# A graph network on one core: closing the last sums, and where a tree of counts is added

## The diff under test

The last copy of the sums waits for one more step of `summed`, which the closing matmuls of zeros now raise, and returns without clearing. TensorE closes the sums right behind the last counts, with no wait for clearing. In the epilogue VectorE's tree is spread otherwise: the first halving stands behind the eviction of block 10, the second behind the last eviction, the third between the first and second softplus chunk, and the fourth behind the third chunk. The last two additions stay where they were, behind the update of block 6.

```diff
-            def empty(t, r):                       # ScalarE
+            def empty(t, r, last=False):
...
-                act.wait_ge(summed, t + 2 + AHEAD)
+                act.wait_ge(summed, t + 2 + AHEAD + last)
                 act.copy(AGG[:, bass.ds(b, 1), :].rearrange("p o d -> p (o d)"), psA[:, :]).then_inc(copied, 1)
+                if last:
+                    return
                 act.wait_ge(copied, t + 1)
                 act.copy(psA[:, :], zerof[:, :]).then_inc(flushed[r], 1)
...
-            empty(NT, NT % 2)
+            empty(NT, NT % 2, last=True)
...
-            def empty(t, r):                       # VectorE
+            def empty(t, r, last=False):
...
-                dve.wait_ge(summed, t + 2 + AHEAD)
+                dve.wait_ge(summed, t + 2 + AHEAD + last)
...
+                if last:
+                    return
                 dve.wait_ge(counts_copied, t + 1)
                 dve.memset(psN[:, 0, :], 0.0)
                 dve.memset(psN[:, 1, 0:HALF - D], 0.0).then_inc(counts_flushed[r], 1)
...
-            empty(NT, NT % 2)
+            empty(NT, NT % 2, last=True)
...
-            pe.wait_ge(flushed[NT % 2], NT // 2 + 1)
-            pe.wait_ge(counts_flushed[NT % 2], NT // 2 + 1)
-            open_sums(False, True)
+            open_sums(False, True).then_inc(summed, 1)
...
             for b in range(SB):
                 if on_vector(b):
                     dve.wait_ge(agg_turned, b - b % 2 + 2)
                     dve.tensor_copy(pairs[:, b // 2, :, b % 2, :],
                                     bank[4 + b % 4][:, :].rearrange("p (s w) -> p s w", s=8)).then_inc(agg_in[1], 1)
+                if b == 10:
+                    dve.wait_ge(loops, SB)
+                    halve(tree[:, 0:5, :], narrow(0, 5), narrow(10, 15))
...
-            dve.wait_ge(loops, SB)
-            halve(tree[:, 0:5, :], narrow(0, 5), narrow(10, 15))
+            chain.link(halve(tree[:, 5:10, :], narrow(5, 10), narrow(15, 20)))
             soften(0)
-            chain.link(halve(tree[:, 5:10, :], narrow(5, 10), narrow(15, 20)))
+            chain.link(halve(tree[:, 0:5, :], tree[:, 0:5, :], tree[:, 5:10, :]))
             soften(1)
             soften(2)
+            chain.link(halve(tree[:, 0:2, :], tree[:, 0:2, :], tree[:, 2:4, :]))
             dve.wait_ge(x_in, 32)
             for b in CHUNKS[0]:
                 last = update(b)
             chain.link(last)
             variances(0)
-            chain.link(halve(tree[:, 0:5, :], tree[:, 0:5, :], tree[:, 5:10, :]))
             update(5)
             scales(0)
-            chain.link(halve(tree[:, 0:2, :], tree[:, 0:2, :], tree[:, 2:4, :]))
             update(6)
             chain.link(halve(tree[:, 0, :], tree[:, 0, :], tree[:, 1, :]))
             halve(dsum[:, 0:CUT], tree[:, 0, :], tree[:, 4, :]).then_inc(sum_dve, 1)
```

More of the change, by code:

```diff
@@ L1532, in _, with halve, narrow @@
             chain = Chain(dve, v_chain)
+            def halve(to, left, right):
+                return dve.tensor_tensor(to, left, right, ALU.add)
+            def narrow(b0, b1):
+                return AT[:, b0:b1, 0:CUT]
             for b in range(SB):
```

## What the kernel has to compute

```python
h = relu(layernorm(x)); x = x + L0(h, src, dst, ...)     # agg = segment_sum(x_ij, idx_i)
h = relu(layernorm(x)); x = x + L1(h, src, dst)
def gcn_conv(x, W, b, src, dst, n):
    h = x @ W.T
    s = concatenate([src, arange(n)]); d = concatenate([dst, arange(n)])
    deg = zeros(n).at[d].add(1.0)
    dinv = where(deg > 0, deg ** -0.5, 0.0)
    return segment_sum(h[s] * (dinv[s] * dinv[d])[:, None], d, n) + b
```

## Where the time went without the edit

| | us |
|---|---|
| median of 3 runs (lowest, highest) | 740.53 (740.1, 741.89) |
| the profiled execution's own time | 740.11 |
| its span | 738.2 |
| busy: TensorE matmul, VectorE, ScalarE, GpSimd | 646.0, 586.5, 502.6, 434.0 |

### Profiler output for the unedited kernel

How to read it: one execution, slowest core, us unless ns; L and a number is a source line. 1 busy time by engine, 2 the same in 40 slices (tenths; PEclk the granted TensorE clock), 3 DMA queues, 4 the chain that set the end, 5 groups by cost and what they waited for, 6 DMA issues and landing times. The chain is left out here.

```text
span 738.2 us, 17421 instructions
## 1 busy us (share of the span) xinstructions
PE 646.0 (88%) x4486; PEld 468.4 (63%) x4486; DVE 586.5 (79%) x1680; ACT 502.6 (68%) x1427; POOL 434.0 (59%) x485
## 2 busy tenths in 40 slices
PE   0487647999999999999999999999999998889898
PEld 0476625666666666676667666676666677886543
DVE  9999827888889889888988988898888983857113
ACT  0699628878887887788788788788878855343240
POOL 4194467777777777677777777767777726600000
PEclk9999968999999999999999999999999999989999
DMA  6553025656446545645555554555465866672003
GB/s 214 185 192 140 24 79 170 193 153 198 153 145 191 166 146 165 191 147 157 167 178 153 167 180 148 172 166 166 146 187 169 144 75 188 131 129 50 0 1 139
DMA packets 34603, 108.24 MB, mean 147 GB/s; under 512 B 7933, under 2 KB 14448, under 8 KB 34328
## 3 DMA queue, kind: packets, MB, share of 16 engines
q0 software_dynamic: 21024, 82.40, 38.4%
q1 hardware_dynamic: 12882, 25.10, 12.0%
q10 hardware_dynamic: 672, 0.43, 0.2%
HBM read 91.81 MB, written 9.54 MB: 137 GB/s over the span
## 5 line engine op out<-in xcount | busy, mean ns | idle before, releaser
L776 POOL DMA_INDIRECT loop_rec<-rec_dram,loop_stage x192 | 187.4, 976 | 91.8 <-issue 52.9
L1052 PE MATMUL loop_psA<-loop_prod,loop_shot 128*64 128x512 f32 x1488 | 204.8, 360 | 21.7 <-DVE loop_prod L956 11.0
L838 ACT ACTIVATE loop_shot<-loop_hot,loop_rec 128x64 f32<-128x64 f32 x744 | 196.7, 336 | 29.6 <-DVE loop_hot L914 28.9
L782 POOL DMA_INDIRECT loop_node<-node_dram,loop_rec x186 | 178.9, 962 | 56.7 <-issue 48.5
L1052 PEld LDWEIGHTS loop_psA<-loop_prod,loop_shot 128*64 128x64 f32 x1488 | 160.1, 137 | 70.9 <-issue 36.4
L943 DVE SCALAR_TENSOR_TENSOR loop_along<-loop_node,loop_rec,loop_along 128x128 f32<-128x128 f32 x372 | 103.2, 346 | 32.5 <-ACT loop_along L845 32.5
L1038 PE MATMUL loop_psW<-bias,ones 128*128 128x512 f32 x186 | 108.6, 584 | 0.7 <-DVE loop_hr L934 0.7
L956 DVE TENSOR_TENSOR loop_prod<-loop_psW,loop_node 128x384 f32<-128x384 f32 x186 | 101.7, 547 | 0.0
L952 DVE TENSOR_TENSOR loop_prod<-loop_psW,loop_node 128x256 f32<-128x256 f32 x186 | 78.1, 420 | 12.8 <-PE loop_psW L1042 5.6
L1052 PE MATMUL loop_psN<-loop_node,loop_khot 128*128 128x128 bf16 x372 | 83.1, 305 | 1.1 <-DVE loop_psN L967 1.1
L1052 PE MATMUL loop_psA<-loop_prod,loop_hot 128*64 128x128 f32 x372 | 81.0, 299 | 0.0
(11 more groups left out here) (253 smaller groups left out, 1117.2 us busy)
## 6 DMA issues: line engine op xcount, KB each, us to landing
end_swap<-AT SPq DMA_DIRECT2D x2, 1600.0 KB, 16.0
AT<-end_swap SPq DMA_DIRECT2D x2, 1600.0 KB, 16.2
loop_rec<-rec_dram,loop_stage POOLq DMA_INDIRECT x192, 2.7
loop_node<-node_dram,loop_rec POOLq DMA_INDIRECT x186, 4.7
rec_dram<-sort_REC SPq DMA_DIRECT2D x1, 2656.2 KB
node_dram<-sort_X SPq DMA_DIRECT2D x10, 256.0 KB, 2.9
sort_X<-in_x_dram SPq DMA_DIRECT2D x1, 2304.0 KB
end_X<-in_x_dram SPq DMA_DIRECT2D x1, 2304.0 KB
```

Of the source, the lines that this page charges most:

```text
L776: pool.indirect_dma_start(out=rec[:, q, j, :], out_offset=None, in_=rec_dram, in_offset=bass.IndirectOffsetOnAxis(ap=stage[:, q, j:j + 1], ...
L782: pool.indirect_dma_start(out=node[:, q, j, :], out_offset=None, in_=node_dram, in_offset=bass.IndirectOffsetOnAxis(ap=rec[:, q, j, DST:DS ...
L838: last = act.activation(shot[:, p, j, c, :], hot[:, p, j, :], ACT.Copy, scale=rec[:, q, j, CO + c:CO + c + 1])
L1052: return pe.matmul(dst, left, right, start=False, stop=False, skip_group_check=True)
```

## Expected

Bound: the path setting the end, through the loop's end and epilogue, with the returning counts capping the tree's gain. Gains of 1.0 + 3.5 + about 0.3 us gave 735.7 us, range 733.4 to 738.4.

## Timing with the edit

New time over old: 0.9938, so faster.

| | us |
|---|---|
| changed kernel, median of 5 runs (lowest, highest) | 736.82 (735.87, 737.61) |
| kernel before, 5 runs beside them | 741.89 (740.1, 742.66) |
| ratio, 95% interval | 0.9938 [0.9919, 0.9956] |
| profiled execution: its own time, its span | 735.87, 733.7 |

The change is worth 0.62%, 4.6 us (3.3 to 6.0). The forecast was 735.7 us, 4.8 us under the 740.53 of the first three runs of the kernel before.

What follows compares the result with a forecast made beforehand.

Steps and rivals of the forecast that it cites:

- The closing: Loop's end: closing matmuls run before the last copies, clearing and TensorE's second wait are gone; about 1.0 us gained.
- The moved additions: Epilogue: additions of 2.13 and 0.95 us move into VectorE's idle gaps of 1.9 and 1.8 us; nothing charged there.
- About 1 us of slack in the transfers: Epilogue: the copy putting the counts back, still moving data between 669 and 670 us, was taken to have about 1 us spare.
- 3.5 us for the tree: Epilogue: final sum of counts comes 3.1 us sooner; the returning copy caps the gain at 3.1 to 4.1 us; 3.5 taken.
- The clock at the start of the epilogue: Transposes of 7.22 us: the fall to 0.50 may go with shorter idling, worth up to 1.7 us, counted at about 0.3.
- The later fall of the clock: Degrees, transposes, first-layer matmuls: TensorE idles less ahead of them, so its clock of 0.50 could vanish; no separate size given.
- The way to a slower kernel: Neighbour sums: half of their 17.42 us at half clock after waiting for counts gives back 8.7 against 4.5 gained, 744.7 us.

## Afterwards

### Why the prediction was right, and which of its steps missed

**The cause.** The kernel became 4.6 us faster (ratio 0.9938), where 4.8 were forecast, and most of it comes from the sum of counts being ready 3.1 to 3.2 us sooner. The neighbour sums need the counts back in AT, and the two transfers that bring them are issued only upon that sum. The change takes two additions, 2.13 and 0.95 us, out of VectorE's way to it. In a trial on the changed kernel, four matmuls ahead of the degrees kept TensorE's clock up and made its own way to the neighbour sums some 3 us quicker; the chain of waits then ran from the sum through 0.59 us of issue and 20.21 us of transfer to the neighbour sums. From the end of the sum to the first neighbour sum it is 20.95 to 21.34 us in five of the six kernels' traces, the kernel before included; in the sixth, with the wait at the loop's end filled with matmuls, TensorE's clock was down longer and it is 22.57. So the kernel gains what the sum gains. With the tree's new places alone it was 3.9 us faster (2.7 to 5.0), and its trace 3.46 us shorter from the last counts on. The rest is the closing of the sums, 0.4 to 1.0 us, and, in some executions, the clock behind it.

**The closing, predicted at 1.0 us: right, as an upper figure.** Closing the sums ahead of the copies took the way from the last counts to the first transposes from 2.95 to 1.97 us in the changed kernel, but to 2.22 us in the kernel with this closing alone and to 2.54 in the changed kernel with the four added matmuls. From VectorE's last copy to TensorE's first transpose it was 0.33 us in the changed kernel, and 0.59 and 0.90 in these two. What makes the change of stage vary wasn't tried. The closing alone made the kernel 1.9 us faster (0.9 to 2.8).

**The moved additions cost nothing in their new places, as these are idle time of VectorE: right.** The updates of x begin behind a wait of 0.46 us in the changed kernel, and the 32 transposes issued around the first halving take 3.73 us as before.

**About 1 us of slack in the transfers, and so 3.5 us for the tree: the step that failed.** The prediction had TensorE's own way (degrees, transposes, first-layer matmuls) end last, and took 1 us of slack from transfers that still moved data between 669 and 670 us. The rows of the kernel before that decide it are the last addition of the sum, the issue of the second transfer, the last square root of the degrees and the start of the neighbour sums (from the timelines of VectorE, SyncE and ScalarE, and from the chain):

```profile
649.39 0.56 DVE L1565 TENSOR_TENSOR end_dsum<-end_Y 128x384 f32<-128x384 f32 x1
650.61 0.65 SPq L1228 DMA_DIRECT2D AT<-end_swap  x1
...
670.49 0.31 ACT L1455 ACTIVATE end_dinv<-end_bank 128x128 f32<-128x128 f32 x1
671.15 17.42 PE end_bank L1350 x40
```

That transfer landed 20.3 us behind its issue, at about 670.9, and the neighbour sums started 0.24 us behind the landing, just as they did where TensorE was early. The last thing that their start needs from TensorE's own way is that last square root, on ScalarE. It ended at 670.80, and where it came last (with the tree's new places alone, and with the wait at the loop's end filled) the neighbour sums started 0.10 us behind it. So by its own way TensorE would have started at about 670.9 (an estimate from these rows): the transfers had no slack, they ended last by some 0.2 us. The eviction that ends at 671.07, which the prediction took for the end of this way, isn't waited for. The sum of counts came 3.2 us sooner with the tree's new places alone, and 3.1 in the changed kernel once the 1.5 us of the clock are taken off; no more than that goes through the transfers. The 3.5 was nearly met (3.46) by luck: in the execution with the tree's new places alone the second transfer took 19.9 us instead of 20.3, and the interval behind the sum was 0.25 us shorter.

**The clock at the start of the epilogue, up to 1.7 us and counted at 0.3: right in kind, unsure in size.** In the changed kernel's profiled execution TensorE idled 1.39 us, the clock stayed at full and the 48 transposes took 5.74 us instead of 7.22. With the same closing and 1.64 or 1.95 us of idle time, in two other kernels, they took 7.23. Filling the wait with matmuls, in the kernel before, brought 5.74 as well. In each of these executions the term was about 0 or 1.5 us; a fraction can only be a mean over them, and how often the clock stays up isn't shown.

**The later fall of the clock could vanish: it didn't.** It began at about 647.5 us in the changed kernel and was over by 655. Nor would it have helped: with four matmuls in the idle stretch ahead of the degrees the clock stayed up and the time stayed where it was (ratio 0.9946 beside 0.9938), since TensorE then waited 3.23 us for the transfers and ran the neighbour sums partly at half clock.

**The way to a slower kernel: seen in small.** The prediction had TensorE wait for the counts and run the neighbour sums at half clock. That happened with the idle stretch ahead of the degrees filled, at a price of 1.7 us (19.12 for 17.42) and not 8.7, as the clock was down for only part of them. The Trainium skill, "TensorE: Matmul & The Clock Gate", section "HAM oscillation — how this bites in real kernels", describes matmuls that restart at the half rate behind each wait for a DMA. The trace agrees in the half rate but not in its start: behind the wait of 3.23 us TensorE restarted at 667.80, the clock read 1.00 at 666 to 668 us and 0.80 at 668 to 670, and 0.50 only at 670 to 672.

The sum came out well, 735.7 forecast and 736.82 measured, although its parts move by more than that difference from run to run; that it came so close is partly luck.

### What to carry to other kernels

When two paths leave the same instruction, find how long each takes from it to the place where they meet, issue and landing included, before speaking of slack: here they took 21.2 and about 21.0 us, and making the shorter one 3 us quicker gave nothing. Work that stands ahead of the instruction that releases a long transfer is worth moving into idle time, as the two additions were here. And compare two traces from the last point that the change can't have touched: here 0.93 us of difference was there before the loop began.

### What the runs showed of the hardware

A short idle stretch of TensorE can halve its clock. At the change of stage the clock fell to 0.50, the lower of its two levels, behind 1.64 us and stayed at 1.00 behind 1.39; with the wait of 2.01 us filled it stayed up, and the fall behind the degrees went away when a stretch of 0.83 us was filled. The length alone doesn't decide it: in the kernel before, a stretch of 1.63 us ended at 645.62, and the clock read 1.00 from 646 to 648. The fall came about 2 us behind the stretch at the degrees: they began at 645.41 in the changed kernel, and the clock, at a mean of 0.88 from 646 to 648 and at 0.50 from 648 to 650, fell at about 647.5.

A GpSimd instruction can be held up by a halving on VectorE. A scaling of one column took 2.23 us in the changed kernel, issued with VectorE's halving at 620.81, and 0.23 where no halving ran (timelines of GpSimd, the changed kernel and the one with the closing alone):

```profile
620.82 2.23 POOL L1252 TENSOR_SCALAR b2c<-b2c 128x1 f32<-128x1 f32 x1
```

```profile
621.07 0.23 POOL L1252 TENSOR_SCALAR b2c<-b2c 128x1 f32<-128x1 f32 x1
```

The Trainium skill, "SBUF — State Buffer", section "Who interferes with whom", says that a VectorE instruction with two inputs in SBUF contends with a GpSimd instruction that reads SBUF. Of VectorE's two-port modes the Trainium skill says there that whoever issues first gets the shared ports for the whole instruction while the other is blocked. The trace agrees, and shows such a hold for a halving too: GpSimd's 2.23 us, begun 0.01 us behind it, beside the halving's 2.15. It cost nothing here, as GpSimd's part of the counts ended at 642.71, ahead of VectorE's at 645.36.
